# The second products of a mixture-of-experts layer: two plain-float32 column halves in place of three passes over split factors

## The chip, the cores and the metric

One core of a Trainium2 chip. The metric is the device time of one execution of the whole kernel in microseconds; the kernel before takes 1142.34 us (median of three runs, 1142.23 to 1146.08).

Engine names follow the profile: PE is TensorE's matmul, PEld its weight load, DVE VectorE, ACT ScalarE, POOL GpSimd, SP SyncE. L2860 is line 2860 of the kernel.

## The reference

The network has four steps on x of 4096 tokens by 256 columns (16 x 256 in the first phases): x += tanh(g) * layer(layernorm(x)), with an mLSTM attention, a LoRA feed-forward, a softmax attention and a mixture of experts. Only the last is touched:

```
sh = gelu(einsum('nd,sdh->snh', xf, sw1) + sb1[:, None, :])          # 2 shared experts, h = 512
shared_out = (einsum('snh,shd->nd', sh, sw2) + sb2.sum(0)) / S
topv, topi = top_k(xf @ router_w + router_b, 2)
probs = softmax(topv)
comb = einsum('nke,nk->ne', one_hot(topi, E), probs)                 # E = 8 experts
h = gelu(einsum('nd,edh->enh', xf, w1) + b1[:, None, :])
y = einsum('enh,ehd->end', h, w2) + b2[:, None, :]                   # the second product
out = shared_out + einsum('ne,end->nd', comb, y)
```

## The kernel before

The program has four phases, each with one instruction list per engine, written out by hand and tied by semaphores: the mLSTM attention (A), the feed-forward (B), the attention (C) and the mixture of experts (D, `phase_moe`). The first three, up to about 677 us, are not touched. Phase D has three parts that follow one another on every engine's queue.

`moe_route` takes the tokens in 16 chunks of 256. For a chunk it normalises the rows, transposes them, computes the router's gates, ranks the tokens of each expert, and runs the first shared expert: `hidden` (the first product and its gelu, four blocks of 128 hidden units) and `output` (the second product, L2847 to L2862). GpSimd meanwhile scatters the normalised rows to their expert's places in DRAM with 64 indirect DMAs (L2513); a scatter waits until the gelu of some chunk is done (`gelu_hi`). Toward the end the first two tiles of the next part are prepared.

`moe_experts` computes the chosen experts on 39 tiles of 256 sorted rows. `pipeline` (L89) writes out the order of a step on each engine from `ORDER`; on TensorE one step is: one block of tile i+1 (`begin`), the transposes of tile i+2 (`turn_in`, L2975), three more blocks of tile i+1 (`first`), and the second product of tile i (`second`, L3164 to L3175). Which expert a tile belongs to is known only at run time: SyncE reads its number and loads that expert's first weights (`e_raw`), GpSimd rounds them (`e_hi`, L3025), VectorE forms the rest (`e_lo`, L3090). The second weights of all eight experts lie in SBUF, split in advance into `w2_hi` and `w2_lo`, and TensorE reads the expert's number to address them. After a tile VectorE adds the bias (`de_ys`, L3133) and GpSimd scatters the rows (L3033).

`moe_combine` runs the second shared expert on the 16 chunks (`hidden`, `outputs`, L3336 to L3345) while VectorE gathers and weighs the experts' rows, adds all to x, and SyncE stores it.

Every product of the phase has float32 factors a and b. Each is split into a rounded part (hi, type fp32r) and the rest (lo), and `three_passes` (L29) adds three matmuls over them:

```
tensor.matmul(out, lhs_hi, rhs_hi, start=start, stop=False)
tensor.matmul(out, lhs_hi, rhs_lo, start=False, stop=False)
return tensor.matmul(out, lhs_lo, rhs_hi, start=False, stop=stop)
```

For the second product the left factor is the gelu's result g, so ScalarE runs each gelu twice (`g_full` in float32 and `g_hi`, L3067 and L3068), and VectorE forms `g_lo` (L3111; L2631 in the routing). A second product is 2 halves of 128 tokens by 4 blocks of 128 hidden units: 8 products of 128 x 128 by 128 x 256, 24 matmuls. The weights' own splits are `split` in `moe_route` (L2574 on ScalarE, L2718 on VectorE) and `split_last` (experts).

Plain-float32 matmuls on a part of the array's columns are already in use in phases A and C. `values` in A (L1002) weighs two heads (GH = 2) of a group (GROUPS = 4) for each of 16 sequences (B = 16), a head on 64 columns:

```
for i in range(GH):
    h = GH * g + i
    out = hvt[g % 2][SLOT * i:SLOT * (i + 1), :]
    if j == 0:
        pe.matmul(out[:, 0:S], va[u][:, 0, h, :], c_mat[:, h % CR, 0:S], start=True, stop=True)
```

The gates before it (L670, L677) do the same with two 64-column halves b = 0, 1, and `weigh_values` in C (L2118) with four heads of 32 columns.

Of the kernel before, what the change touches and what calls it, by code (L numbers as in the profile page):

```python
# [2267 lines left out]
def phase_moe(nc, x_all, tanh_g, ident, half_neg, passed, routed, router_w, router_b, w1_in, b1_in, w2_in, b2_in, out):  # L2268
# [6 lines left out]
    with ExitStack() as ctx:  # L2275
# [5 lines left out]
        class M:  # L2281
# [54 lines left out]
def moe_route(nc, S, M, ctx, sem_of, x_all, tanh_g, ident, half_neg, routed, w1_in, router_b, b1_in, w2_in, z_rows, zt_kept):  # L2336
# [36 lines left out]
    def tokens_at(u, part):  # L2373
        if u < 2:
            return routed.tokens(u, part)
        return M.w2_hi[:, TURNED_AT[u], KD * part:KD * part + KD, :]
# [6 lines left out]
    zt_in = [M.w2_hi[:, 2 + u].rearrange("p m d -> p (m d)").rearrange("p (k c t) -> p k c t", k=2, c=KD) for u in range(2)]  # L2383
# [17 lines left out]
    w2_hi, w2_lo, g_full, g_hi, g_lo = M.s2_hi, M.s2_lo, M.g_full, M.g_hi, M.g_lo  # L2401
# [9 lines left out]
    with nc.sbuf_tensor("dr_z", [P, TILES - routed.TILES, S.WIDE], F32) as z:  # L2411
        w2_raw = z[:, TILES - 2 * PT:TILES - PT, 0:D]
# [13 lines left out]
    pool_ready, act_ready = sem("pool_ready"), sem("act_ready")  # L2426
# [4 lines left out]
    hid_done, gelu_hi, gelu_full, gelu_lo = sem("hid_done"), sem("gelu_hi"), sem("gelu_full"), sem("gelu_lo")  # L2431
# [65 lines left out]
    def on_gpsimd(pool):  # L2497
# [6 lines left out]
        def scatter(i):  # L2504
# [5 lines left out]
            pool.wait_ge(gelu_hi, KF * (2 * group + 3) + apart if i > 0 else 2 * KF)  # L2510
# [37 lines left out]
    def on_scalar(act, turn_experts):  # L2548
# [8 lines left out]
        def hidden(n, m):  # L2557
            act.wait_ge(hid_done, n * KF + m + 1)
            after(act, gelu_lo, n * KF + m + 1 - GR)
            if m == 0:  # L2560
                after(act, y_done, n - 1)
            act.activation(g_full[:, m % GR, :], hid_bank(n, m)[:, 0:TOK], ACT.Gelu, bias=b1[:, E, m:m + 1]).then_inc(gelu_full, 1)
            act.activation(g_hi[n % 2][:, m, :], hid_bank(n, m)[:, 0:TOK], ACT.Gelu, bias=b1[:, E, m:m + 1]).then_inc(gelu_hi, 1)  # L2563

        def split(e):
            group = [e in experts for experts in LOADED].index(True)
            act.wait_ge(weights_loaded[group], 32)
            if e in TURNED_AT:
                turned_all(act, TURNED_AT.index(e))
            if e == 2:  # L2570
                act.wait_ge(hid_done, (CHUNKS - 1) * KF)
            if e == 3:
                act.wait_ge(hid_done, CHUNKS * KF)
            act.activation(M.w2_hi[:, e], M.w2_lo[:, e].bitcast(F32), ACT.Copy).then_inc(split_hi, 1)  # L2574
# [11 lines left out]
        act.wait_ge(shared_loaded, 16)  # L2586
        act.activation(w2_hi[:], w2_raw, ACT.Copy).then_inc(act_ready, 1)
        for h in range(CHUNKS):
            for m in range(KF):
# [4 lines left out]
                if (h, m) in SPLITS:  # L2594
                    split(SPLITS[h, m])
                if (h, m) in FIRST_TILES:
                    split_first(FIRST_TILES[h, m])
        split(2)
        act.wait_ge(diff_done, GROUPS)
        act.activation(den[:], diff[:], ACT.Exp).then_inc(exp_done, 1)  # L2600
        split(3)
        turn_experts(act)

    def on_vector(dve, turn_experts):
# [131 lines left out]
        for m in range(2):  # L2736
            hidden(0, m)
        dve.wait_ge(act_ready, 1)
        dve.tensor_tensor(w2_lo[:], w2_raw, w2_hi[:], ALU.subtract).then_inc(ready, 1)
        for h in range(CHUNKS):  # L2740
            for m in range(KF):
# [6 lines left out]
                if h >= 1 or m >= 2:  # L2748
                    hidden(h, m)
# [9 lines left out]
                if (h, m) in SPLITS:  # L2759
                    split(SPLITS[h, m])  # L2760
# [4 lines left out]
            if h == CHUNKS - 1:  # L2765
                split(2)
                split(3)
# [16 lines left out]
    def on_tensor(pe, turn_experts):  # L2784
# [31 lines left out]
        def hidden(n, m):  # L2816
# [5 lines left out]
            after(pe, gelu_hi, n * KF + m + 1 - HR)  # L2822
# [10 lines left out]
        def hidden_late(n, u):  # L2833
            pe.wait_ge(zt_loaded[u], 8 * (n - u) + (16 - 16 * ((DIRECT + 1 - u) // 2)))
            for m in range(KF):
                if isinstance(n, int) and n == MID:
                    if m < HR:
                        pe.wait_ge(gelu_hi, MID * KF - (MID * KF - 1 - m) % HR)
                    else:
                        pe.wait_ge(pos_done, GROUPS - 1)  # L2840
                else:
                    pe.wait_ge(gelu_hi, KF * n + (m + 1 - KF))
# [624 lines left out]
```

## Time and profile before

| | |
|---|---|
| median of three runs | 1142.34 us (1142.23 to 1146.08) |
| the profiled execution | 1145.97 us |
| its span in the trace | 1144.2 us |
| mean granted clock of TensorE | 0.968 of 2.4 GHz |
| TensorE busy | 1074.1 us (94%), 9246 matmuls |
| VectorE busy | 879.7 us (77%) |
| ScalarE busy | 696.4 us (61%) |
| GpSimd busy | 452.2 us (40%) |

The profile is that of one execution. A line of a timeline has the start, the time from the first start to the last end, the engine, line, operation, what it writes and reads, and how many records it joins (x4); one record of a matmul lasts about 0.28 us, because it covers its way through the pipeline, and the next begins before it has ended. Rates are therefore read from start to start. The last phase begins at about 677 us and ends at 1144: the routing to 801.5, the start of the experts to 818.45, the experts' steady tiles to 1048.2, the combination from there. The chain that ended last lies in the last two of these on TensorE alone (`d_bank`, L32 to L34).

### The profile page before, as it was taken

Reading aid. Unit: us, or ns where it says so; the run is one execution under the profiler, and the core shown is the slowest. Engines: PE = TensorE matmul, PEld = TensorE weight load, DVE = VectorE, ACT = ScalarE, POOL = GpSimd, SP = SyncE. Lnnn points to the kernel's source line nnn. Section 1 sums busy time; section 2 is a strip of 40 time slices with the busy share of each in tenths; the row PEclk is TensorE's granted clock in tenths of the full one; section 3 lists DMA queues with packets and bytes.
Section 4 is the critical chain, followed back from the end, with each engine's and each line's share of the span. In section 5 each row is a group of like instructions: output and inputs, shape, how many; then the busy total and the mean of one; then the engine's idle time right before and its main releaser. Section 6 shows DMA issues by size and latency. Waiting matters only on the chain. (4 is left out here: it accounts for less than half of the span.)

```text
span 1144.2 us, 28427 instructions
## 1 busy us (share of the span) xinstructions
PE 1074.1 (94%) x9246; PEld 927.5 (81%) x9247; DVE 879.7 (77%) x2092; ACT 696.4 (61%) x1584; POOL 452.2 (40%) x560
## 2 busy tenths in 40 slices
PE   6589988999997899999999879998899999999998
PEld 4367666889896677777777559998899999999998
DVE  8789997866676688888888748885677767766776
ACT  3589985664662576666766654476555655656554
POOL 4268874712302010212110023776566666664000
PEclk9789999999998699999999988999999999999999
DMA  9666621000006364544445016887565655554864
GB/s 322 198 230 227 223 99 57 1 0 0 0 15 112 79 144 86 113 97 102 104 96 103 14 57 226 303 315 250 172 214 175 178 171 174 177 171 164 276 223 137
DMA packets 100801, 166.14 MB, mean 145 GB/s; under 512 B 11996, under 2 KB 73276, under 8 KB 98524
## 3 DMA queue, kind: packets, MB, share of 16 engines
q1 hardware_dynamic: 93180, 145.41, 44.1%
q0 software_dynamic: 6816, 19.15, 4.6%
q8 instruction: 56, 0.92, 0.3%
q10 hardware_dynamic: 704, 0.30, 0.2%
q14 instruction: 45, 0.37, 0.1%
HBM read 104.40 MB, written 34.36 MB: 121 GB/s over the span
## 5 line engine op out<-in xcount | busy, mean ns | idle before, releaser
L1926 DVE TENSOR_REDUCE c_mx<-d_bank 128x2 f32<-128x512 f32 x256 | 164.4, 685 | 18.6 <-PE d_bank L2080 18.2
L1841 ACT ACTIVATE c_probs<-c_t 128x512 f32<-128x512 f32 x248 | 134.7, 598 | 25.2 <-PE c_t L2106 24.1
L3067 ACT ACTIVATE d_g_full<-d_bank,d_e_bias 128x256 f32<-128x256 f32 x156 | 77.1, 494 | 101.2 <-PE d_bank L34 101.1
L3033 POOL DMA_INDIRECT d_y_rows<-de_ys,de_to_row x78 | 102.5, 1315 | 70.4 <-DVE de_ys L3133 55.9
L1767 POOL CAST c_ct_hi<-c_c_raw 128x512 fp32r<-128x512 f32 x15 | 9.2, 611 | 209.7 <-PE c_misc L34 209.7
L32 PE MATMUL d_bank<-de_zt_hi,d_e_hi 128*128 128x256 f32 x312 | 90.5, 290 | 1.3 <-DVE de_zt_lo L2965 1.3
L34 PE MATMUL d_bank<-d_w_hi,d_g_lo 128*128 x312 | 88.4, 283 | 0.0
L32 PE MATMUL d_bank<-d_w_hi,d_g_hi 128*128 x312 | 88.3, 283 | 0.0
L33 PE MATMUL d_bank<-d_w_lo,d_g_hi 128*128 x312 | 88.3, 283 | 0.0
L34 PE MATMUL d_bank<-de_zt_hi,d_e_lo 128*128 128x256 f32 x312 | 87.7, 281 | 0.0
L33 PE MATMUL d_bank<-de_zt_lo,d_e_hi 128*128 128x256 f32 x312 | 87.4, 280 | 0.0
L3068 ACT ACTIVATE d_g_hi<-d_bank,d_e_bias 128x256 fp32r<-128x256 f32 x156 | 77.9, 499 | 0.0
L32 PE MATMUL d_bank<-d_s_hi,d_g_hi 128*128 128x256 f32 x256 | 73.8, 288 | 0.0
L34 PE MATMUL d_bank<-d_s_hi,d_g_lo 128*128 128x256 f32 x256 | 73.3, 286 | 0.0
L33 PE MATMUL d_bank<-d_s_lo,d_g_hi 128*128 128x256 f32 x256 | 73.2, 286 | 0.0
L2106 PEld LDWEIGHTS c_t<-c_qt,c_kt 50*128 50x128 f32 x496 | 38.0, 190 | 42.1 <-ACT c_probs L1841 20.4
L1504 PE MATMUL b_y<-b_w,b_g_hi 128*128 128x288 f32 x256 | 70.3, 301 | 0.4 <-DVE b_g_lo L1337 0.4
L2118 PE MATMUL c_o<-c_probs,c_va 128*32 128x256 f32 x1024 | 69.4, 389 | 1.0 <-ACT c_probs L1841 1.0
L1505 PE MATMUL b_y<-b_w,b_g_lo 128*128 128x288 f32 x256 | 68.9, 296 | 0.0
L2106 PE MATMUL c_t<-c_qt,c_kt 50*128 50x256 f32 x496 | 63.8, 337 | 5.2 <-ACT c_probs L1841 4.1
L842 ACT ACTIVATE a_decay<-a_mb,a_tok_all 128x256 f32<-128x256 f32 x128 | 64.0, 500 | 5.2 <-POOL a_mb_late L785 3.9
L3111 DVE TENSOR_TENSOR d_g_lo<-d_g_full,d_g_hi 128x256 fp32r<-128x256 f32 x156 | 61.3, 432 | 7.0 <-ACT d_g_hi L3068 5.2
(438 smaller groups left out, 3722.8 us busy)
## 6 DMA issues: line engine op xcount, KB each, us to landing
d_e_raw<-in_w SPq DMA_DIRECT2D x39, 514.0 KB, 3.6
a_mb<-a_maxima SPq DMA_DIRECT2D x15, 1024.0 KB, 6.5
d_w_hi<-d_zt_kept SPq DMA_DIRECT2D x26, 512.0 KB, 3.9
d_z_in<-d_z_rows SPq DMA_DIRECT2D x39, 272.0 KB, 2.8
c_kt<-c_k_hi SPq DMA_DIRECT2D x64, 128.0 KB, 3.1
c_qt<-c_q_hi SPq DMA_DIRECT2D x64, 128.0 KB, 3.7
d_w_lo<-d_y_rows SPq DMA_DIRECT2D x16, 512.0 KB, 4.6
d_zt_kept<-d_w_hi SPq DMA_DIRECT2D x20, 256.0 KB, 3.2
```

Of the source, the lines that this page charges most:

```text
L32: tensor.matmul(out, lhs_hi, rhs_hi, start=start, stop=False)
L33: tensor.matmul(out, lhs_hi, rhs_lo, start=False, stop=False)
L34: return tensor.matmul(out, lhs_lo, rhs_hi, start=False, stop=stop)
L1504: pe.matmul(y[t][:, 0:WIDE], g_hi[:, m, cols], w2[:, m, :], start=(m == 0), stop=False)
L1505: return pe.matmul(y[t][:, 0:WIDE], g_lo[:, m, cols], w2[:, m, :], start=False, stop=(m == KF - 1))
L1841: act.activation(probs[h % PR][:], t_bank(n, p, k), ACT.Exp).then_inc(exp_done, 1)
L1926: dve.tensor_reduce(mx[n % 2][:, :, k, p:p + 1], s_ps[h % SB], AX.X, ALU.max).then_inc(max_done, 1)
L2106: mm = pe.matmul(t_bank(n, p, k)[:, i, :], kt[u][rows, p, i * P:(i + 1) * P], qt[u][rows, p, :], start=True, stop=True)
L2118: mm = pe.matmul(o_ps[OSLOT * i:OSLOT * (i + 1), g % 2, :], va[n % R][:, j, h, :], probs[(n * H + h) % PR][:, j, :], start=(j == 0), stop= ...
L3033: pool.indirect_dma_start(y_rows, bass.IndirectOffsetOnAxis(ap=to_row[r][:, t:t + 1], axis=0), ys[r % 2][:, t, :], None).then_inc(stored[r ...
L3067: act.activation(g_full[:, m, :], hid[m][:, 0:TOK], ACT.Gelu, bias=bias[u][:, m:m + 1]).then_inc(gelu_full, 1)
L3068: act.activation(g_hi[u][:, m, :], hid[m][:, 0:TOK], ACT.Gelu, bias=bias[u][:, m:m + 1]).then_inc(gelu_hi, 1)
```

## The change

In all three parts the second product is made by `by_halves`: for each of its 8 products two plain-float32 matmuls, one for tokens 0 to 63 on the array's columns 0 to 63, one for tokens 64 to 127 on columns 64 to 127, each with the same 256 columns moving. That is 16 matmuls where there were 24.

The factors are no longer split. ScalarE runs each gelu once, into `g` (float32); VectorE's `g_lo` goes; all splits of the second weights go, with their buffers. `w2` holds the experts' second weights as they were loaded. TensorE no longer reads the expert's number in `second`; instead VectorE, after it has copied out tile i, reads the number of tile i+2 and copies that expert's 128 x 1024 weights within SBUF into one of two buffers `w2_now` (`copy_w2`). The copies for tiles 0 and 1 come first on VectorE's queue for the experts, behind the routing's last `output`. The second shared expert's weights are loaded near the start of the experts' part straight to their place. GpSimd's scatters in the routing wait for the same count of gelus as before.

```diff
+def by_halves(tensor, out, lhs, rhs, start, stop):
+    for cols in (slice(0, P // 2), slice(P // 2, P)):
+        mm = tensor.matmul(out[cols], lhs[:, cols], rhs, start=start, stop=stop)
+    return mm
...
         # moe_route, on_scalar (the same in moe_experts and moe_combine)
-            after(act, gelu_lo, n * KF + m + 1 - GR)
             if m == 0:
                 after(act, y_done, n - 1)
-            act.activation(g_full[:, m % GR, :], hid_bank(n, m)[:, 0:TOK], ACT.Gelu, bias=b1[:, E, m:m + 1]).then_inc(gelu_full, 1)
-            act.activation(g_hi[n % 2][:, m, :], hid_bank(n, m)[:, 0:TOK], ACT.Gelu, bias=b1[:, E, m:m + 1]).then_inc(gelu_hi, 1)
+            act.activation(g[n % 2][:, m, :], hid_bank(n, m)[:, 0:TOK], ACT.Gelu, bias=b1[:, E, m:m + 1]).then_inc(gelu_done, 1)
...
-        def split(e):
...
-            act.activation(M.w2_hi[:, e], M.w2_lo[:, e].bitcast(F32), ACT.Copy).then_inc(split_hi, 1)
...
         # moe_route, on_vector
-        def hidden(n, m):
-            dve.wait_ge(gelu_hi, n * KF + m + 1)
-            dve.wait_ge(gelu_full, n * KF + m + 1)
-            dve.tensor_tensor(g_lo[n % 2][:, m, :], g_full[:, m % GR, :], g_hi[n % 2][:, m, :], ALU.subtract).then_inc(gelu_lo, 1)
...
-        def split(e):
-            dve.wait_ge(split_hi, ALL_SPLITS.index(e) + 1)
-            dve.tensor_tensor(M.w2_lo[:, e], M.w2_lo[:, e].bitcast(F32), M.w2_hi[:, e], ALU.subtract).then_inc(split_lo, 1)
...
         # moe_route, on_tensor, output
-                    mm = three_passes(pe, y[:, t, :], (g_hi[u][:, m, cols], g_lo[u][:, m, cols]),
-                                      (w2_hi[:, m, :], w2_lo[:, m, :]), m == 0, m == KF - 1)
+                    mm = by_halves(pe, y[:, t, :], g[u][:, m, cols], w2[:, m, :], m == 0, m == KF - 1)
...
         # moe_experts, on_vector
+        def copy_w2(i, u):
+            e = dve.value_load(M.tiles_at[:, 0, bass.ds(i, 1)], min_val=0, max_val=E - 1)
+            dve.tensor_copy(M.w2_now[u][:], M.w2[:, bass.ds(e, 1)].rearrange("p e m d -> p (e m) d")).then_inc(w2_copied, 1)
...
-            dve.wait_ge(y_done, i + 1)
-            after(dve, stored[u], T * before_last(i, u))
+            alone(dve, y_done, i + 1, passed)
+            alone(dve, stored[u], T * before_last(i, u), passed)
...
+            if not isinstance(i, int) or i + AHEAD < S.PAIR_TILES:
+                copy_w2(i + AHEAD, u)
...
+        for i in range(AHEAD):
+            copy_w2(i, i)
...
         # moe_experts, on_tensor, second
-            e = pe.value_load(M.tiles_at[:, 0, bass.ds(i, 1)], min_val=0, max_val=E - 1)
+            pe.wait_ge(w2_copied, i + 1)
...
-                    hi, lo = [w[:, bass.ds(e, 1), m, :].rearrange("p e f -> p (e f)") for w in (M.w2_hi, M.w2_lo)]
-                    mm = three_passes(pe, y_ps[u][:, t, :], (g_hi[u][:, m, cols], g_lo[u][:, m, cols]), (hi, lo), m == 0, m == KF - 1)
+                    mm = by_halves(pe, y_ps[u][:, t, :], g[u][:, m, cols], M.w2_now[u][:, m, :], m == 0, m == KF - 1)
...
         # moe_combine, on_tensor, outputs
-                    mm = three_passes(pe, out_y, (g_hi[u][:, m, cols], g_lo[u][:, m, cols]),
-                                      (w2_hi[:, m, :], w2_lo[:, m, :]), m == 0, m == KF - 1)
+                    mm = by_halves(pe, out_y, g[u][:, m, cols], w2[:, m, :], m == 0, m == KF - 1)
```

TensorE's order at the start of a second product in the experts, before (a row is the line, the operation, what it writes and reads, and rows by columns; `d_bank` are the PSUM banks, `d_w_hi` and `d_w_lo` the split second weights):

```order
L3165 TENSOR_LOAD d_tiles_at
L3165 ISA x2
L32 ISA
L32 MATMUL d_bank<-d_w_hi,d_g_hi 128x256
L33 REGISTER_ALU
L33 MATMUL d_bank<-d_w_lo,d_g_hi 128x256
L34 MATMUL d_bank<-d_w_hi,d_g_lo 128x256
```

And the same place of the change, from the first product's last rows to the next transposes:

```order
L32 MATMUL d_bank<-de_zt_hi,d_e_hi 128x256
L33 MATMUL d_bank<-de_zt_lo,d_e_hi 128x256
L34 MATMUL d_bank<-de_zt_hi,d_e_lo 128x256
L40 MATMUL d_bank<-d_w_now,d_g 64x256 x16
L32 MATMUL d_bank<-de_zt_hi,d_e_hi 128x256
```

The read of the number and 24 full-width passes have become 16 matmuls of 64 columns, with rounded passes of the first products on both sides.

VectorE's order where the experts begin, before (`de_to_row` are the rows of a tile that GpSimd's scatter and the next loads wait for):

```order
L2636 SCALAR_TENSOR_TENSOR x_all<-d_bank,d_half_tanh,x_all 128x512
L3101 TENSOR_TENSOR de_chosen<-d_z_in,d_tile_expert 128x2
L3104 TENSOR_TENSOR de_chosen<-d_z_in,de_chosen 128x2
L3106 TENSOR_TENSOR de_to_row<-de_chosen,d_spare_rows 128x2
L3111 TENSOR_TENSOR d_g_lo<-d_g_full,d_g_hi 128x256
L2965 TENSOR_TENSOR de_zt_lo<-d_bank,de_zt_hi 128x512
```

and in the change:

```order
L2617 SCALAR_TENSOR_TENSOR x_all<-d_bank,d_half_tanh,x_all 128x512
L3068 TENSOR_LOAD d_tiles_at
L3068 ISA x2
L3069 ISA
L3069 COPY d_w_now<-d_w 128x1024
L3068 TENSOR_LOAD d_tiles_at
L3068 ISA x2
L3069 ISA
L3069 COPY d_w_now<-d_w 128x1024
L3060 TENSOR_TENSOR de_chosen<-d_z_in,d_tile_expert 128x2
L3063 TENSOR_TENSOR de_chosen<-d_z_in,de_chosen 128x2
L3065 TENSOR_TENSOR de_to_row<-de_chosen,d_spare_rows 128x2
```

Two reads of an expert's number and two copies have come between the routing's last addition to x and the selection of the rows, and `d_g_lo` is gone.

The order of TensorE's gates in phase A, which the change leaves as it is (`ag_tz` takes transposes):

```order
L658 MATMUL ag_tz_0<-ident,ag_z 128x128 x4
L658 MATMUL ag_tz_1<-ident,ag_z 128x128 x4
L670 MATMUL ag_g<-ag_kt,ag_wg 64x256 x4
L677 MATMUL ag_g<-a_qt_all,ag_wg 64x256 x4
L658 MATMUL ag_tz_0<-ident,ag_z 128x128 x4
```

Between two sets of transposes the program issues four matmuls of L670 and four of L677.

## Rows read from the trace of the kernel before

**Rows 1.** Windows: us, then busy of PE, PEld, DVE, ACT, POOL, clock, DMA share, GB/s

```profile
697.40:797.70 100.30, 99.30 (x862) 98.68 (x861) 80.56 (x320) 56.97 (x134) 71.66 (x72) 1.00 0.85 290
...
802.30:805.70 3.40, 3.40 (x18) 3.40 (x17) 1.43 (x3) 1.85 (x2) 0.00 (x0) 0.50 0.69 184
...
818.45:1048.20 229.75, 229.72 (x1945) 229.72 (x1945) 164.36 (x374) 131.47 (x334) 142.45 (x149) 1.00 0.58 177
1048.20:1140.30 92.10, 92.06 (x770) 91.86 (x768) 65.88 (x149) 48.31 (x128) 3.57 (x4) 1.00 0.64 215
```

**Rows 2.** Timeline of PE over one tile of the experts

```profile
960.52 0.60 PE L2975 MATMUL d_bank<-ident,d_z_in 128*128 128x128 f32 x4
...
963.07 0.28 PE L32 MATMUL d_bank<-d_w_hi,d_g_hi 128*128 x1
...
965.95 0.28 PE L32 MATMUL d_bank<-de_zt_hi,d_e_hi 128*128 128x256 f32 x1
...
966.65 0.60 PE L2975 MATMUL d_bank<-ident,d_z_in 128*128 128x128 f32 x4
```

**Rows 3.** Timeline of PE in phase A, where 64-column products are made

```profile
121.33 0.65 PE L1002 MATMUL a_hvt<-a_c_mat,a_va 128*64 128x256 f32 x4
121.82 0.39 PE L1004 MATMUL a_hvt<-a_c_mat,a_va 128*64 128x128 f32 x4
122.04 0.60 PE L1002 MATMUL a_hvt<-a_c_mat,a_va 128*64 128x256 f32 x4
122.47 0.39 PE L1004 MATMUL a_hvt<-a_c_mat,a_va 128*64 128x128 f32 x4
122.79 0.48 PE L987 MATMUL b_banks<-a_qt_all,a_kt 32*128 32x256 f32 x2
...
125.03 0.49 PE L1012 MATMUL a_hp<-ident,a_ot 128*128 128x128 f32 x3
125.45 0.65 PE L1002 MATMUL a_hvt<-a_c_mat,a_va 128*64 128x256 f32 x4
```

**Rows 4.** Groups of PE over the whole span: records, then busy us and mean ns

```profile
L33 PE MATMUL d_bank<-d_w_lo,d_g_hi 128*128 x312 | 88.3, 283 | 0.0
...
L1002 PE MATMUL a_hvt<-a_c_mat,a_va 128*64 128x256 f32 x256 | 41.9, 407 | 0.7 <-POOL a_va L792 0.4 <-ACT a_ot L837 0.3
```

**Rows 5.** Timeline of PE at phase A's gates, between two sets of transposes

```profile
22.32 1.08 PE L670 MATMUL ag_g<-ag_kt,ag_wg 128*64 128x256 f32 x8
23.23 1.03 PE L677 MATMUL ag_g<-a_qt_all,ag_wg 128*64 128x256 f32 x8
```

**Rows 6.** Timeline of PE in phase C, where 32-column products are made

```profile
504.84 1.07 PE L2118 MATMUL c_o<-c_probs,c_va 128*32 128x256 f32 x16
505.84 0.39 PE L2106 MATMUL c_t<-c_qt,c_kt 50*128 50x256 f32 x2
```

**Rows 7.** Groups of DVE over the whole span: busy us, mean ns, idle before and releaser

```profile
L3090 DVE TENSOR_TENSOR d_e_lo<-d_e_raw,d_e_hi 128x1024 fp32r<-128x1024 f32 x37 | 45.7, 1235 | 4.9 <-POOL d_e_hi L3025 4.9
L3133 DVE TENSOR_TENSOR de_ys<-d_bank,de_out_bias 128x512 f32<-128x512 f32 x39 | 27.0, 692 | 50.9 <-PE d_bank L34 47.5 <-issue 3.2
...
L213 DVE TENSOR_SCALAR b_w_raw<-b_w_raw,b_inv 128x2048 f32<-128x2048 f32 x2 | 2.6, 1282 | 0.0
```

**Rows 8.** Timeline of DVE behind the second product of rows 2

```profile
966.96 0.69 DVE L3133 TENSOR_TENSOR de_ys<-d_bank,de_out_bias 128x512 f32<-128x512 f32 x1 [1.44 <-PE d_bank L34]
```

**Rows 9.** Timelines of POOL and PE at the end of the routing

```profile
796.03 0.96 POOL L2513 DMA_INDIRECT d_z_rows<-dr_z,dr_pos_i  x1 [0.30 <-issue]
...
801.57 0.65 PE L2975 MATMUL d_bank<-ident,d_z_in 128*128 128x128 f32 x4 [3.83 <-DMA d_z_in<-d_z_rows]
...
806.43 0.28 PE L32 MATMUL d_bank<-de_zt_hi,d_e_hi 128*128 128x256 f32 x1
```

**Rows 10.** Chain of waits at the start of the experts, in order of time

```profile
806.63 0.75 DVE x_all L2636
...
818.48 0.38 PE d_bank L32
```

More of the change, by code:

```diff
@@ L2375, in tokens_at @@
             return routed.tokens(u, part)
-        return M.w2_hi[:, TURNED_AT[u], KD * part:KD * part + KD, :]
+        return M.turned[:, TURNED_AT[u], KD * part:KD * part + KD, :]
     def turned_all(engine, u):
@@ L2382, in moe_route @@
     zt_hi, zt_lo = [tokens_at(u, 0) for u in range(ZR)], [tokens_at(u, 1) for u in range(ZR)]
-    zt_in = [M.w2_hi[:, 2 + u].rearrange("p m d -> p (m d)").rearrange("p (k c t) -> p k c t", k=2, c=KD) for u in range(2)]
+    zt_in = [M.turned[:, 2 + u].rearrange("p m d -> p (m d)").rearrange("p (k c t) -> p k c t", k=2, c=KD) for u in range(2)]
     w1_hi, w1_lo = routed.w1_hi, routed.w1_lo
@@ L2411, in moe_route @@
     with nc.sbuf_tensor("dr_z", [P, TILES - routed.TILES, S.WIDE], F32) as z:
[L2412 removed]
+        pass
     zt_ps = [M.banks[4 + u][:].rearrange("p (c t) -> p c t", c=KD) for u in range(2)]
@@ L2735, in on_vector @@
         stats_part(2)
[L2736 to L2739, printed above, removed]
         for h in range(CHUNKS):
@@ L2934, in moe_experts @@
     LAST_TILE = S.PAIR_TILES - 1
-    kept_at = [first_kept[:], M.e_hi[1][:], M.e_lo[1][:]] + [M.w2_hi[:, 3 + n % 2].rearrange("p m d -> p (m d)") for n in range(3, S.CHUNKS)]
+    kept_at = [first_kept[:], M.e_hi[1][:], M.e_lo[1][:]] + [M.turned[:, 3 + n % 2].rearrange("p m d -> p (m d)") for n in range(3, S.CHUNKS)]
     z_loaded, w_loaded = [sem(f"z_loaded{u}") for u in range(2)], [sem(f"w_loaded{u}") for u in range(2)]
@@ L3133, in second @@
             dve.tensor_tensor(ys[u][:], y_ps[u], out_bias[:, bass.ds(e, 1), :].broadcast_to([P, T, D]), ALU.add).then_inc(y_copied, 1)
-            if isinstance(i, int) and i == LAST_TILE - 1:
-                split_last(1, M.s2_lo, s2_raw, M.s2_hi)
-        pipeline(dve, S.PAIR_TILES, ORDER, {"begin": begin, "split_w": split_w, "turn_in": turn_in, "first": first, "second": second}, per=OR)
+            if not isinstance(i, int) or i + AHEAD < S.PAIR_TILES:
+                copy_w2(i + AHEAD, u)
+        dve.wait_ge(route.tables_done, 1)
+        for loaded in route.weights_loaded:
+            dve.wait_ge(loaded, 32)
+        for i in range(AHEAD):
+            copy_w2(i, i)
+        pipeline(dve, S.PAIR_TILES, ORDER, {"split_w": split_w, "turn_in": turn_in, "second": second}, per=OR)
     def on_tensor(pe):
@@ L3144, in hidden @@
         def hidden(i, u, m):
-            after(pe, gelu_hi, KF * (i - 1) + m + 1)
+            after(pe, gelu_done, KF * (i - 1) + m + 1)
             for c in range(KD):
@@ L3200, in moe_combine @@
     kept, kept_loaded = experts.kept_at, experts.kept_loaded
-    b1, w1_hi, w1_lo, w2_hi, w2_lo = M.b1, M.s1_hi, M.s1_lo, M.s2_hi, M.s2_lo
-    g_full, g_hi, g_lo = M.g_full, M.g_hi, M.g_lo
-    rows = [M.w2_lo[:, u].bitcast(F32) for u in range(RR)]
+    b1, w1_hi, w1_lo, w2 = M.b1, M.s1_hi, M.s1_lo, M.s2
+    g = M.g
+    rows = [M.w2[:, u] for u in range(RR)]
     hid = M.banks[0:HR]
@@ L3252, in on_scalar @@
     def on_scalar(act):
-        act.wait_ge(experts.gelu_lo, KF * S.PAIR_TILES)
         act.wait_ge(experts.y_done, S.PAIR_TILES)
@@ L3275, in probabilities @@
             chain(dve.tensor_tensor(second, first, route.den[:], ALU.mult))
-        def hidden(n):
-            for m in range(KF):
-                dve.wait_ge(gelu_hi, n * KF + m + 1)
-                dve.wait_ge(gelu_full, n * KF + m + 1)
-                dve.tensor_tensor(g_lo[n % 2][:, m, :], g_full[:, m % GR, :], g_hi[n % 2][:, m, :], ALU.subtract).then_inc(gelu_lo, 1)
         def weigh_one(n, k, t):
@@ L3310, in on_vector @@
         for n in range(CHUNKS):
-            hidden(n)
             if n == 0:
@@ L3327, in hidden @@
             for m in range(KF):
-                after(pe, gelu_hi, n * KF + m + 1 - HR)
+                after(pe, gelu_done, n * KF + m + 1 - HR)
                 cols = slice(m * P, (m + 1) * P)
@@ L3353, in on_tensor @@
             if n == 1:
-                pe.wait_ge(experts.last_lo, 2)
+                pe.wait_ge(experts.second_loaded, 16)
                 pe.wait_ge(experts.y_copied, S.PAIR_TILES)
```

113 lines of the change are left out of this document (36 added, 77 removed).

## Prediction

> **What bounds the kernel now.** First the windows of the last phase [rows 1]. In the experts' stage TensorE is busy 229.72 of 229.75 us, in the combination 92.06 of 92.10, both at clock 1.00 (2.4 GHz); of the 229.75 VectorE fills 164.36, ScalarE 131.47, GpSimd 142.45. So in these two stages only the length of TensorE's own work counts, and work that the change takes from other engines gives nothing there. Then the timeline of one tile [rows 2]: the second product starts at 963.07, the next tile's first product at 965.95, so 24 matmuls take 2.88 us, 0.12 each. The whole tile, from transposes to transposes, is 960.52 to 966.65 = 6.13.
>
> **The price of a plain-float32 matmul on half the columns** stands in this trace already, in untouched phases, and everything hangs on counting it rightly. Phase A weighs its values with plain float32, 128 rows by 64 columns, 256 columns moving, on columns 0 to 63 and 64 to 127 in turn: the changed form. The trace has 256 records of it [rows 4], but the program issues 128: 16 sequences, 4 groups, 2 heads. **A plain-float32 matmul leaves two records.** Phase A's gates say the same: the order in the section on the change has x4 and x4 between two sets of transposes, the trace x8 and x8 [rows 5]. (A rounded pass leaves one: the 312 records of `d_w_lo,d_g_hi` [rows 4] are 39 tiles of 8.) So the x4 at 122.04 [rows 3] is one pair of halves, and the next line begins at 122.47: **0.43 us a pair**. The gates' two pairs, 22.32 to 23.23, take 0.91 with their start-up [rows 5]. The clock was full: four transposes take 0.11 more than three (0.60 in rows 2, 0.49 in rows 3), so one takes 0.11 in either place. The halves do run beside each other: in phase C 16 records, 8 matmuls of 32 columns, take 504.84 to 505.84 [rows 6], 0.125 each, where one of 64 columns costs 0.215. But sharing the array out brings no more than one whole array's worth of work in 0.43.
>
> Changing form costs a little more [rows 3]. From the last of three transposes (begun at 125.03 + 2 x 0.11) to the first pair at 125.45 are 0.20 us in place of 0.11: +0.09. The first pair after a change takes 121.33 to 121.82 = 0.49: +0.06. Leaving, the 128-column pair at 122.47 takes 0.32, to 122.79, where the one at 121.82 took 0.22: +0.10. Together 0.25 a product, and I take that, from the same form; the ends are zero (should rounded neighbours not need it) and 0.35 (both sides dearer by some half).
>
> One product after the change: 8 pairs x 0.43 + 0.25 = **3.69 us against 2.88: +0.81**. At no cost of changing it is +0.56, at 0.35 +0.91.
>
> The Trainium skill, page "FP8 and Floating Point Precision", section "TensorE Precision Notes", states that true FP32 is four passes through the array. With the 0.12 us of a pass in rows 2 that would be an estimate of 0.48 a pair, some 0.4 more a product, and a time near 1224. The trace agrees with a price well above two passes, but measures 0.43, and that is what the sum uses.
>
> **Part by part.**
> *Experts.* 38 of the 39 products lie in that window (1945 matmuls by 52 a tile is 37.4, a few records missing), with no idle time to take them in: 38 x 0.81 = +30.8. What is removed is hidden under TensorE: four `d_g_lo` a tile on VectorE, four second gelus on ScalarE, TensorE's read of the expert's number. Added to VectorE is one copy of 128 x 1024 a tile, with a read of the number. No row shows it. Half of the one-operand 128 x 2048 is 0.64, a two-operand 128 x 1024 costs 1.24 [rows 7]: the price lies between. At the dear end VectorE's tile is 1.0 from the product's end (965.95) to `de_ys` at 966.96 [rows 8], 0.69 for that, 2.0 for read and copy, 1.24 for the split and 0.69 for a low part of the same size: 5.6 us, under TensorE's 6.13 + 0.81 = 6.94. What queues behind the copy is the split for a tile that TensorE begins a whole product later. So the copy costs nothing; without that cover 5.6 would set the step, still the smaller. The waits that now stand alone order the same things as before.
>
> *Combination.* 16 products, back to back with 16 hidden parts, no idle time: 16 x 0.81 = +13.0. The last lies on the path too, as the final additions wait for it.
>
> *Routing.* From output 0, in the window from 697.40, to its loop's end TensorE is busy 99.30 of 100.30 us [rows 1]; the loop ends at 801.57 - 3.83 = 797.7 [rows 9]. It holds 15 outputs: +12.2, ending at 809.9. GpSimd's 64 scatters end with the one at 796.03, and their rows are loaded back by 801.57 [rows 9]. The last ones wait for gelus of chunk 13 at most, whose block TensorE runs two and a half chunks (some 14 us) before its loop ends; ten us later is still about 793, so the scatters stay where they are. TensorE therefore no longer sits idle 3.83 us for the loaded rows. What followed that wait goes as well: from 802.30 to 805.70 the clock was 0.50 (1.2 GHz) [rows 1], and transposes and output 15 took 801.57 to 806.43 = 4.86 [rows 9]. After the change they take 0.5 + 3.69 and end at 814.0: +7.6.
>
> *Start-up of the experts.* The chain goes from VectorE's x_all at 806.63 over small selections, SyncE's loads, GpSimd's cast and VectorE's low part to TensorE at 818.48 [rows 10]. The two first copies now stand between x_all and the selections: two times 0.64 to 1.24, and 0.5 to 0.8 for the read, 2.3 to 4.1. I take 2.8, near the one-operand row, since a copy has one operand. The extra 0.81 of the first of the 39 products lies beside this chain. Late next are the row selection, the loads behind it, and tile 2's first product: 7.6 + 2.8 = +10.4. Low end: no cost of changing and cheap copies, 7.6 - 16 x 0.25 + 2.3 = +5.9. High end: 7.6 + 16 x 0.1 + 4.1, and 2 us if the longer idle time halves the clock again as after 797.7: +15.3.
>
> Sum: 10.4 + 30.8 + 13.0 = **+54.2**. The profiled execution took 1145.97 (span 1144.2), 3.6 above the median of the runs, 1142.34, and near the highest of them. On it the sum gives 1200; on the median, which a comparison goes by, 1196.5, say **1196 us**. Low: 5.9 + 54 x 0.56 = 36, so 1178. High: 15.3 + 54 x 0.91 = 64, so 1207.
>
> **Rivals.**
> 1. *Faster: a pair in 0.22.* If two records that start together were the pair, a product would be 8 x 0.215 + 0.25 = 1.97, so -0.91. For it: a row of x4 does not say whose halves its records are. Against: the counts, twice over [rows 4, 5]. Experts 38 x 0.91 = 34.6 and combination 15 x 0.91 = 13.7 less (the last one's tail stays VectorE's), routing at most 3 less, as GpSimd's scatters then set its end: about 1092. It decides below (2.88 - 0.25) / 8 = 0.33 a pair. Chance 0.05. The Trainium skill, page "TensorEngine Tiling (Array Packing)", section "Theoretical Speedup", gives up to twofold for a dimension of at most 64; here both are 128, and rows 6 show a gain only for narrow matmuls that share one array's time.
> 2. *Changing form is free* between rounded matmuls. For it: my rows have transposes and row tiles as neighbours. Against: every change of form in rows 3 costs. 1178 to 1183. Chance 0.17.
> 3. *The start-up grows*: copies at 1.24, reads at 0.8, an idle TensorE and a halved clock. For it: what followed the 3.83 us of idle time [rows 1, 9]. Against: few us are at stake. 1200 to 1207. Chance 0.16.
> 4. *Nothing happens*, the longer product being hidden. It needs idle time on TensorE that rows 1 don't have. Chance 0.01.
>
> **How the numbers follow.** My own case, 1183 to 1200, has 0.61. The range, 1178 to 1207, takes in cases 2 and 3 and leaves out 1. A difference of 0.5% (5.7 us) is about what a measurement here can tell from none: faster 0.05, same 0.01, slower 0.94.
>
> **What would show it.** In the profile after, the 16 matmuls of a product leave 32 records; the product lasts 3.6 to 3.8 us and the tile 6.9; TensorE has no idle time in experts and combination; VectorE's idle time before `de_ys` grows beyond the 50.9 us of rows 7; the wait of 3.83 us before the first transposes is gone. Wrong would be a tile of 5.2 us (rival 1), or idle time on TensorE in the steady tiles, which would mean that another engine sets them.

## The result and the profile after

The changed kernel takes 1198.21 us (median of 8 runs, 1195.50 to 1202.54), the kernel before 1142.35 us in the same comparison. The ratio is 1.0489, 95% interval 1.0466 to 1.0513: slower by 4.9%. The forecast was 1196 us, slower, with a range of 1178 to 1207. The profiled execution of the change took 1195.71 us (span 1194.0).

First the groups of PE of the change, over the whole span:

```profile
L40 PE MATMUL d_bank<-d_w_now,d_g 128*64 128x256 f32 x1248 | 143.1, 382 | 0.0
...
L40 PE MATMUL d_bank<-d_s,d_g 128*64 128x256 f32 x1024 | 117.3, 382 | 0.0
```

1248 records are 39 tiles of 32, 1024 are 32 shared products of 32. The program issues 16 matmuls a product, so a plain-float32 matmul leaves two records, as rows 4 and 5 had it.

Then the timeline of PE over one tile of the experts, for [rows 2]:

```profile
961.49 0.60 PE L2940 MATMUL d_bank<-ident,d_z_in 128*128 128x128 f32 x4
...
963.93 0.28 PE L34 MATMUL d_bank<-de_zt_hi,d_e_lo 128*128 128x256 f32 x1
964.14 3.67 PE L40 MATMUL d_bank<-d_w_now,d_g 128*64 128x256 f32 x32
967.75 0.39 PE L32 MATMUL d_bank<-de_zt_hi,d_e_hi 128*128 128x256 f32 x1
967.98 0.28 PE L33 MATMUL d_bank<-de_zt_lo,d_e_hi 128*128 128x256 f32 x1
...
968.57 0.60 PE L2940 MATMUL d_bank<-ident,d_z_in 128*128 128x128 f32 x4
```

The product lasts from 964.14 to 967.75 = 3.61 us where [rows 2] had 2.88. It begins 0.21 after the rounded pass before it (0.12 between two such passes), and behind it the first rounded pass takes 0.23. The tile is 968.57 - 961.49 = 7.08 us in place of 6.13.

The windows of the last phase, cut at the same events as in the table below (us, then busy of PE, PEld, DVE, ACT, POOL, clock, DMA share, GB/s):

```profile
672.92:689.05 16.13, 13.61 (x86) 13.50 (x87) 12.36 (x45) 7.25 (x13) 6.72 (x22) 0.68 0.61 198
689.05:800.30 111.25, 111.25 (x982) 89.09 (x981) 54.36 (x257) 36.06 (x72) 67.64 (x72) 1.00 0.83 281
800.30:804.49 4.19, 4.19 (x39) 2.62 (x37) 1.44 (x2) 1.88 (x2) 2.72 (x4) 1.00 0.00 0
804.49:819.19 14.70, 12.34 (x91) 10.43 (x89) 7.28 (x15) 4.96 (x10) 7.02 (x11) 0.88 0.36 111
819.19:1083.93 264.74, 264.74 (x2251) 207.06 (x2249) 136.88 (x256) 90.26 (x185) 142.21 (x146) 1.00 0.50 153
1083.93:1194.00 110.07, 106.28 (x898) 82.13 (x896) 40.63 (x86) 30.40 (x64) 2.91 (x4) 1.00 0.55 182
```

And the same stretches before, of which [rows 1] had some:

```profile
677.48:697.46 19.98, 16.09 (x87) 15.71 (x87) 15.46 (x52) 10.64 (x22) 6.90 (x22) 0.57 0.52 175
697.46:797.60 100.14, 99.14 (x862) 98.62 (x861) 80.40 (x320) 56.81 (x134) 71.66 (x72) 1.00 0.85 290
797.60:806.43 8.83, 5.00 (x30) 4.86 (x29) 4.33 (x6) 5.47 (x7) 0.00 (x0) 0.81 0.59 178
806.43:818.48 12.05, 9.77 (x82) 9.39 (x81) 7.17 (x16) 7.13 (x18) 8.79 (x11) 1.00 0.54 169
818.48:1048.20 229.72, 229.72 (x1945) 229.72 (x1945) 164.33 (x374) 131.47 (x334) 142.42 (x149) 1.00 0.58 177
1048.20:1144.20 96.00, 92.06 (x770) 91.86 (x768) 66.52 (x150) 48.31 (x128) 3.57 (x4) 1.00 0.62 209
```

| stretch | before | after | moved | forecast |
|---|---|---|---|---|
| first gates to output 0 | 19.98 | 16.13 | -3.9 | 0 |
| to the end of output 14 | 100.14 | 111.25 | +11.1 | +12.2 |
| wait, transposes, output 15 | 8.83 | 4.19 | -4.6 | -4.6 |
| to tile 2's first product | 12.05 | 14.70 | +2.7 | +2.8 |
| experts | 229.72 | 264.74 | +35.0 | +30.8 |
| combination and end | 96.00 | 110.07 | +14.1 | +13.0 |
| sum | 466.72 | 521.08 | +54.4 | +54.2 |

The table begins at the first gates, at 677.48 before and 672.92 after. The phases ahead of them, which the change leaves as they are, took 4.56 us less in this execution of the change; over all the profiled executions here they end between 672.92 and 678.35. So the two spans differ by 49.8 us where the last phase differs by 54.4 and the medians by 55.9.

VectorE's busy time in the experts fell from 164.33 to 136.88 us and ScalarE's from 131.47 to 90.26, and TensorE is busy every microsecond of both. What left the other engines bought nothing there. TensorE lost its 3.83 us wait of [rows 9], and VectorE now waits 114.1 us in front of `de_ys` where it was 50.9 in [rows 7], 70.2 of it behind TensorE (47.5). The groups of DVE after have:

```profile
L3084 DVE TENSOR_TENSOR de_ys<-d_bank,de_out_bias 128x512 f32<-128x512 f32 x39 | 27.0, 692 | 114.1 <-PE d_bank L40 70.2 <-issue 43.9
```

### The profile page after: what moved, and what is told of

Read it like the earlier page. It is cut to its first block and busy times, and to the rows that moved or that the text cites. A ratio compares the mean times of both kernels' runs of the same rounds, so it can differ in the third digit from the quotient of the medians.

```text
span 1194.0 us, 28151 instructions
## 1 busy us (share of the span) xinstructions
PE 1132.7 (95%) x9814; PEld 879.9 (74%) x9814; DVE 794.1 (67%) x1837; ACT 607.4 (51%) x1290; POOL 448.1 (38%) x560
## 5 line engine op out<-in xcount | busy, mean ns | idle before, releaser
L3029 ACT ACTIVATE d_g<-d_bank,d_e_bias 128x256 f32<-128x256 f32 x156 | 74.1, 475 | 177.1 <-PE d_bank L34 172.8
L40 PE MATMUL d_bank<-d_w_now,d_g 128*64 128x256 f32 x1248 | 143.1, 382 | 0.0
L40 PEld LDWEIGHTS d_bank<-d_w_now,d_g 128*64 128x64 f32 x1248 | 86.3, 137 | 44.6
L40 PE MATMUL d_bank<-d_s,d_g 128*64 128x256 f32 x1024 | 117.3, 382 | 0.0
L3084 DVE TENSOR_TENSOR de_ys<-d_bank,de_out_bias 128x512 f32<-128x512 f32 x39 | 27.0, 692 | 114.1 <-PE d_bank L40 70.2
L40 PEld LDWEIGHTS d_bank<-d_s,d_g 128*64 128x64 f32 x1024 | 70.8, 137 | 35.8 <-issue 0.2
L32 PE MATMUL d_bank<-de_zt_hi,d_e_hi 128*128 128x256 f32 x312 | 95.3, 306 | 0.4 <-DVE de_zt_lo L2930 0.4
L32 PEld LDWEIGHTS d_bank<-de_zt_hi,d_e_hi 128*128 128x128 f32 x312 | 59.7, 191 | 15.2 <-issue 14.6
L3213 ACT ACTIVATE d_g<-d_bank,d_b 128x256 f32<-128x256 f32 x64 | 30.4, 475 | 75.8 <-PE d_bank L34 75.8
L32 PE MATMUL d_bank<-d_turned,d_sw_hi 128*128 128x256 f32 x216 | 64.3, 298 | 0.0
```

The lines of the kernel that those rows point to most:

```text
L40: mm = tensor.matmul(out[cols], lhs[:, cols], rhs, start=start, stop=stop)
L3029: act.activation(g[u][:, m, :], hid[m][:, 0:TOK], ACT.Gelu, bias=bias[u][:, m:m + 1]).then_inc(gelu_done, 1)
```

## The experiments

Ratios are to the kernel before; the change has 1.0489.

**e1: whole width.** One matmul in place of the two halves.

```diff
-    for cols in (slice(0, P // 2), slice(P // 2, P)):
-        mm = tensor.matmul(out[cols], lhs[:, cols], rhs, start=start, stop=stop)
-    return mm
+    return tensor.matmul(out, lhs, rhs, start=start, stop=stop)
```

> Each second product as 8 plain-float32 matmuls over all 128 columns, not 16 over halves; all else of the change kept. Theory: a plain-float32 matmul of 256 columns occupies the whole array for 0.43 us however its columns are shared out, and the 0.25 to 0.35 us on top are the price of changing to halves and back. Then the product takes 8 x 0.43 = 3.45 us, the tile 6.7 us (7.08 with halves, 6.13 before), and the time is 1198 - 70 x 0.35 = about 1173 us. Rival 1: the halves running beside each other do save time, so that whole columns take longer: a tile above 7.1 us and a time above 1198 us, up to 1440 us if two halves beside each other cost half of a whole one. Rival 2: the price on top belongs to the type and not to the sharing of columns: tile 7.08, time 1198 us.

Measured: 1181.32 us, ratio 1.0330 [1.0298, 1.0362]; its profiled execution has a span of 1171.7. The timeline of PE over one tile of e1:

```profile
963.54 0.60 PE L2938 MATMUL d_bank<-ident,d_z_in 128*128 128x128 f32 x4
...
965.99 0.28 PE L34 MATMUL d_bank<-de_zt_hi,d_e_lo 128*128 128x256 f32 x1
966.11 3.62 PE L39 MATMUL d_bank<-d_w_now,d_g 128*128 128x256 f32 x16
969.37 0.47 PE L32 MATMUL d_bank<-de_zt_hi,d_e_hi 128*128 128x256 f32 x1
969.68 0.28 PE L33 MATMUL d_bank<-de_zt_lo,d_e_hi 128*128 128x256 f32 x1
...
970.27 0.60 PE L2938 MATMUL d_bank<-ident,d_z_in 128*128 128x128 f32 x4
```

The 8 whole matmuls leave 16 records. The tile is 6.73 us, and the product begins 0.12 after its neighbour, with no gap. The next pass is recorded 3.26 us after the product's start but lasts 0.31 to the one behind it, in place of 0.12; together that is 3.57, or 8 x 0.43 and one pass. So of the 0.95 us that the halves cost a tile, 0.60 is plain float32 itself (8 x 0.43 = 3.44 for 2.88, +0.56) and 0.35 the change to half columns and back. The theory held for the tile. The time fell by 17 us between the medians and by 22 between the two profiled spans, where 25 were expected.

**e2: quarters.** `by_halves` over four quarters of 32 columns.

```diff
-    for cols in (slice(0, P // 2), slice(P // 2, P)):
+    for c in range(4):
+        cols = slice(P // 4 * c, P // 4 * (c + 1))
```

> Each second product as 32 plain-float32 matmuls over quarters of 32 columns. Theory: four quarters beside each other take the 0.43 us of two halves, as in phase C; product and tile as with halves (7.08 us), time 1198 us within 4 us. Rival: finer sharing makes the array faster in proportion (a quarter row in half the time): product 2.1 us, tile 5.4 us or what another engine sets, time near 1090 us.

Measured: 1202.44 us, ratio 1.0509 [1.0482, 1.0535], not to be told from the halves. The timeline of PE in e2:

```profile
961.40 0.60 PE L2941 MATMUL d_bank<-ident,d_z_in 128*128 128x128 f32 x4
...
964.06 3.66 PE L41 MATMUL d_bank<-d_w_now,d_g 128*32 128x256 f32 x64
...
968.47 0.60 PE L2941 MATMUL d_bank<-ident,d_z_in 128*128 128x128 f32 x4
```

64 records in the time of the 32 above, and a tile of 7.07 us. Finer sharing buys nothing: four quarters take what two halves take.

**e3: halves in blocks.** Four matmuls in a row on one half, then four on the other; the three callers now hand over the factors of all four at once (not shown).

```diff
-    for cols in (slice(0, P // 2), slice(P // 2, P)):
-        mm = tensor.matmul(out[cols], lhs[:, cols], rhs, start=start, stop=stop)
+    for cols in (slice(0, P // 2), slice(P // 2, P)):
+        for m in range(len(lhs)):
+            mm = tensor.matmul(out[cols], lhs[m][:, cols], rhs[m], start=(m == 0), stop=(m == len(lhs) - 1))
...
```

> The same 16 half-width matmuls, but four in a row on columns 0 to 63 and then four on 64 to 127, not in turn. Theory: the halves run beside each other only where neighbours in the queue lie on different halves, so a row of four on one half runs one after another at 0.43 us each: product 16 x 0.43 + 0.3 = 7.2 us, tile 10.5 us, time 1198 + 70 x 3.4 = about 1435 us. Rival: what starts together are the two records of one matmul, each half as long; then the order does not matter: product 3.8 us, tile 7.08 us, 1198 us. A part of it (the queue reaching over two or three matmuls) would lie between.

Measured: 1271.31 us, ratio 1.1100 [1.1068, 1.1131]. The timeline of PE in e3:

```profile
967.22 4.70 PE L41 MATMUL d_bank<-d_w_now,d_g 128*64 128x256 f32 x32
971.85 0.39 PE L32 MATMUL d_bank<-de_zt_hi,d_e_hi 128*128 128x256 f32 x1
```

The product takes 4.63 us: neither 3.6 nor 7.2. The rival falls, since with two records of one matmul beside each other the order could not matter: what overlaps are matmuls on different halves, and their order in the queue decides how much. But my 7.2 was wrong too. The timelines of e3 and of the change, cut off 0.92 us after the product's start, count the records that have begun by then:

```profile
967.22 1.29 PE L41 MATMUL d_bank<-d_w_now,d_g 128*64 128x256 f32 x5
```

```profile
964.14 1.29 PE L40 MATMUL d_bank<-d_w_now,d_g 128*64 128x256 f32 x9
```

Five records are two matmuls and the start of a third, on one half alone, where the change has begun nine on both. Up to 969.05, another 0.91 us, e3 begins seven more, and only the last four of its 32 come one by one again, after 970.89. By these counts the second half begins in e3 while the first still has the fourth matmul of its block to begin, and about 0.9 us at each end of the product are left to one half.

**e4: three rounded passes in the changed kernel.** `by_halves` issues the same full-width rounded matmul three times; `g` and `w2_now` have the rounded type, and the first weights stand in for the second ones in routing and combination (not shown). The low parts are left out, so this measures the form alone and does not compute the layer.

```diff
-    for cols in (slice(0, P // 2), slice(P // 2, P)):
-        mm = tensor.matmul(out[cols], lhs[:, cols], rhs, start=start, stop=stop)
-    return mm
+    tensor.matmul(out, lhs, rhs, start=start, stop=False)
+    tensor.matmul(out, lhs, rhs, start=False, stop=False)
+    return tensor.matmul(out, lhs, rhs, start=False, stop=stop)
...
```

> The change with its matmuls put back to 24 rounded passes over 128 columns: three times the same rounded factors; the low parts are left out, and in routing and combination the first weights stand in for the second ones as the moving factor. All that the change took from VectorE, ScalarE and GpSimd stays away, and its copies stay. Theory: the form of the matmuls alone makes the change slower; tile 6.13 us, combination as before, and against the kernel before only the routing's start is faster by some 4 us and a wait of 1 us is gone; time 1134 to 1141 us. Rival: the copies or their waits cost part of the 0.95 us a tile: tile above 6.3 us and a time above 1146 us.

Measured: 1139.36 us (10 runs) against 1143.65, ratio 0.9955 [0.9939, 0.9972]. The timeline of PE in e4, two tiles' transposes:

```profile
963.08 0.60 PE L2940 MATMUL d_bank<-ident,d_z_in 128*128 128x128 f32 x4
969.23 0.60 PE L2940 MATMUL d_bank<-ident,d_z_in 128*128 128x128 f32 x4
```

The tile is 6.15 us, as before, with VectorE's copies in it. So the form of the matmuls is the whole loss, and all that the change took from the other engines, less what its copies cost, is worth some 4 us. The trace shows them in the routing: the experts' first transposes come 116.7 us after the first gates, where they came after 124.1, and part of that goes again in the start-up behind it (14.0 us to tile 2's first product, for 12.05).

**e5: the first copies later.** `copy_w2(0)` and `copy_w2(1)` move from in front of the experts' loop to behind the row selections of tile 1.

```diff
-        for i in range(AHEAD):
-            copy_w2(i, i)
...
+            if isinstance(i, int) and i == AHEAD - 1:
+                for first_tile in range(AHEAD):
+                    copy_w2(first_tile, first_tile)
```

> The change with its two first copies of weights moved on VectorE behind the row selections of tiles 0 and 1. In the profile of the change TensorE waits 0.41 and 1.95 us in the start-up of the experts, and tile 2's first product begins 14.7 us after the routing's last one (12.05 before). Theory: the two copies with their reads stand in the chain there; without them the 14.7 shrink to between 12.3 and 12.7 us, TensorE's waits go, everything after is TensorE's own work: 1196 us. Rival: the loads behind the selections are late by themselves, the copies lie beside them: 14.7 stays, 1198 us.

Measured: 1198.10 us, ratio 1.0476 [1.0444, 1.0508], not to be told from the change, so the 2 us expected do not show in the time. In the trace the stretch is 12.43 us in place of 14.70, as expected, but only half of it by the expected way. The timelines of PE before, in the change and in e5, the wait for tile 2's rows:

```profile
811.56 0.63 PE L2975 MATMUL d_bank<-ident,d_z_in 128*128 128x128 f32 x4 [0.98 <-DMA d_z_in<-d_z_rows]
```

```profile
811.36 0.80 PE L2940 MATMUL d_bank<-ident,d_z_in 128*128 128x128 f32 x4 [1.95 <-DMA d_z_in<-d_z_rows]
```

```profile
810.45 0.63 PE L2940 MATMUL d_bank<-ident,d_z_in 128*128 128x128 f32 x4 [1.40 <-DMA d_z_in<-d_z_rows]
```

These transposes begin 5.13 us into the stretch before (from 806.43), 6.87 in the change (from 804.49) and 5.65 in e5 (from 804.80). So the copies' new place brings them 1.22 us earlier, near the two copies' 1.4 (0.70 each, at e6). The windows tell the rest: first the whole stretch in e5, where the change had a clock of 0.88 (above), then from these transposes to tile 2's first product, in the change and in e5:

```profile
804.80:817.23 12.43, 10.60 (x90) 8.83 (x88) 6.55 (x13) 4.95 (x10) 5.26 (x8) 1.00 0.43 131
```

```profile
811.36:819.19 7.83, 7.83 (x55) 6.30 (x55) 3.65 (x5) 2.02 (x4) 5.34 (x8) 0.78 0.47 163
```

```profile
810.45:817.23 6.78, 6.35 (x54) 4.75 (x54) 2.39 (x3) 2.02 (x4) 3.60 (x5) 1.00 0.55 190
```

The clock stayed at 1.00 in e5. In the change TensorE ran at half clock for 3.4 us, from 0.3 us behind its wait of 1.95 us on, and that is the other 1.05 us. The length of the wait does not decide it: in e1 TensorE waited 2.05 us at the same place, and its clock stayed at 1.00.

```profile
806.60 0.63 PE L2938 MATMUL d_bank<-ident,d_z_in 128*128 128x128 f32 x4 [2.05 <-DMA d_z_in<-d_z_rows]
```

```profile
806.60:813.33 6.73, 6.21 (x39) 5.45 (x39) 2.39 (x3) 2.02 (x4) 3.60 (x5) 1.00 0.57 188
```

**e6: the copies doubled.** `w2_now` gets twice the room and each copy writes 128 x 2048; TensorE reads the first half of it (not shown).

```diff
-            dve.tensor_copy(M.w2_now[u][:], M.w2[:, bass.ds(e, 1)].rearrange("p e m d -> p (e m) d")).then_inc(w2_copied, 1)
+            dve.tensor_copy(M.w2_now[u][:].rearrange("p e m d -> p e (m d)"), M.w2[:, bass.ds(e, 1)].rearrange("p e m d -> p (e m) d").broadcast_to([P, 2, KF * D])).then_inc(w2_copied, 1)
```

> The change with each copy of an expert's weights twice as long (128 x 2048, the second half into space that nothing reads). Theory: the copy is hidden in the steady tiles: tile 7.08 us as in the change, VectorE busier by some 0.6 us a tile; only the two copies in the start-up count, +1.2 us, 1199 us. Rival: the copies are part of the tile's 0.95 us (through VectorE's queue, or by holding up GpSimd's scatters): tile 7.2 to 7.7 us and 1204 to 1222 us.

Measured: 1199.04 us, ratio 1.0486 [1.0451, 1.0520]. The groups of DVE, the copy in the change (whole span) and in e6 (steady tiles):

```profile
L3069 DVE COPY d_w_now<-d_w 128x1024 f32 x39 | 27.2, 699 | 6.5 <-issue 3.1
```

```profile
L3069 DVE COPY d_w_now<-d_w 128x2048 f32 x37 | 45.5, 1229 | 6.1 <-issue 2.6
```

The timeline of PE in e6, two tiles' transposes:

```profile
965.79 0.60 PE L2940 MATMUL d_bank<-ident,d_z_in 128*128 128x128 f32 x4
972.86 0.60 PE L2940 MATMUL d_bank<-ident,d_z_in 128*128 128x128 f32 x4
```

The tile stays at 7.07 to 7.08 us, and tile 2's first product comes after 15.79 us in place of 14.70: +1.1, the two longer copies. In the steady tiles the copy is hidden.

**e7: VectorE's start filled again.** Three subtractions of no use, as long as what the change took away there.

```diff
         stats_part(2)
+        for m in range(2):
+            dve.tensor_tensor(M.w2_now[0][:, m, :], x_all[:, 0, :], x_all[:, 1, :], ALU.subtract)
+        dve.tensor_tensor(M.w2_now[1][:], x_all[:, 0:KF, :], x_all[:, KF:2 * KF, :], ALU.subtract)
```

> The change with three subtractions of no use put where VectorE had its low parts and the split of the shared weights at the start of the routing (two of 128 x 256, one of 128 x 1024, about 2.1 us). In the profiles output 0 begins 19.98 us after the first gates before the change, 16.1 after it. Theory: that work on VectorE alone delayed the first chunks: output 0 goes back to 18 to 20 us, with a longer stretch at half clock, and the time to 1200 to 1202 us. Rival: ScalarE's second gelus and its copy of the shared weights made the delay: output 0 stays at 16 to 17 us, 1198 us.

Measured: 1203.09 us, ratio 1.0523 [1.0487, 1.0560], an interval that overlaps the change's. Output 0 begins after 17.55 us, below the 18 to 20 expected. The timelines of PE before and in e7 have one wait that the change had lost:

```profile
686.57 0.60 PE L2802 MATMUL d_bank<-d_rw,d_w_hi 128*128 128x16 f32 x2 [1.37 <-DVE d_w_hi L2626]
```

```profile
685.80 0.59 PE L2771 MATMUL d_bank<-d_rw,d_turned 128*128 128x16 f32 x2 [1.37 <-DVE d_turned L2612]
```

That 1.37 us is VectorE's. The other 2.5 us of the 3.9 belong to the clock: TensorE is busy 16.09 us there before, 13.65 in e7 and 13.61 in the change, on the same matmuls, and the clock's mean in this stretch is 0.57 before, 0.71 in e7, 0.68 in the change, and 0.76 in e5, which has the change's own instructions there and reaches output 0 after 14.44 us. How long TensorE stays at half clock at this place differs between executions of the same work, so it is not shown that the change had a part in it.

**e8 and e9: the kernel before with its routing's start in another order.** Both keep the three passes and all arithmetic. e8 moves VectorE's start work behind the first chunk's norm; e9 also puts low parts of chunks 1 and 2 behind the choice and ranking of experts. The diff is e8's.

```diff
         stats_part(2)
-        for m in range(2):
-            hidden(0, m)
-        dve.wait_ge(act_ready, 1)
-        dve.tensor_tensor(w2_lo[:], w2_raw, w2_hi[:], ALU.subtract).then_inc(ready, 1)
...
+                    if h == 0 and m == 2:
+                        hidden(0, 0)
+                        hidden(0, 1)
                     hidden(h, m)
...
+                if h == 0 and m == 3:
+                    dve.wait_ge(act_ready, 1)
+                    dve.tensor_tensor(w2_lo[:], w2_raw, w2_hi[:], ALU.subtract).then_inc(ready, 1)
```

> The kernel before with two low parts and the split of the shared weights moved on VectorE from in front of the routing's loop to behind the first chunk's turned rows and norm. Nothing else is changed; three passes as before. Theory: output 0 begins 16.5 to 18 us after the first gates in place of 19.98, and the time is 2 to 3.5 us below the kernel before (ratio 0.997 to 0.998). Rival 1: what is moved is late at its new place (output 0 waits for the low parts): no gain or a loss of 1 us. Rival 2: GpSimd's scatters set the routing's end, so that an earlier output 0 gives nothing: no difference.

> The kernel of the last run (three passes, VectorE's start work moved) and on top of it VectorE's low parts of chunk 1 put behind the choice of the experts, and the first two of chunk 2 behind the first ranking, so that GpSimd's 64 scatters can begin earlier. In the profiles the first scatter begins 29.6 us after the first gates before, 27.8 with the start work moved, 24.5 in the change; TensorE waits 3.8 to 3.9 us for the scattered rows at the routing's end in the first two. Theory: the scatters, back to back, set the routing's end, so the first one at about 25.5 us brings the first transposes of the experts from 124.1 to 120 or 121 us after the first gates; 1139 to 1140 us, ratio 0.997. Rival: the later low parts hold up ScalarE's gelus and with them TensorE's first products or the scatters: no gain, ratio 0.999 to 1.002.

Measured: e8 1142.05 us, ratio 0.9995 [0.9970, 1.0020]; e9 1144.92 us, ratio 1.0000 [0.9979, 1.0021]. Neither shows a gain. In e8 output 0 begins after 16.26 us, without the 1.37 us wait, so VectorE alone had made that wait; but the first transposes of the experts come only 2.2 us earlier (121.9 after the first gates for 124.1), since TensorE still waits there, as the timeline of PE in e8 has it:

```profile
797.69 1.11 PE L2977 MATMUL d_bank<-ident,d_z_in 128*128 128x128 f32 x4 [3.90 <-DMA d_z_in<-d_z_rows]
```

In e9 the first scatter began 27.46 us after the first gates, not at 25.5, and that wait was 3.83. An order with an earlier scatter was not found.

No version that computes the whole result beat the kernel before by more than can be measured.

## Why the prediction was right

*What bounds the kernel.* Right. e6 doubles VectorE's copies and e4 takes the matmul form back, and the tile follows TensorE alone: 7.08 and 6.15.

*The price of a pair, 0.43 us, and two records a matmul.* Right, and the step on which the sign hung. Rival 1, a pair in 0.22, would have given a tile of 5.2. e1 shows why halving does not help: a whole matmul takes the 0.43 us of a pair of halves. e3 shows that what starts together are different halves.

*The cost of changing form, 0.25.* The mechanism was right, the size too small: e1 puts it at 0.35, the upper end that I kept for the range. I counted the entry (+0.09), the first pair (+0.06) and the exit (+0.10). The tile shown above has them: the entry is 0.21 for 0.12, and the product's 3.61 is 0.17 above 8 x 0.43. The piece I left out is the first rounded pass behind the product, 0.23 in place of 0.12. This term is most of the experts' miss, +35.0 for +30.8 (0.92 a product), and with it the combination's, +14.1 for +13.0 (0.88). Rival 2, changing form for nothing, falls.

*Routing.* Here the sum was 5 us too high, and that hid the other miss: the total agreed to 0.2 us because two errors of opposite sign met, which is luck. I gave the removal of VectorE's work no gain where TensorE waits for VectorE, at the first chunks; 1.37 us of the 3.9 us there is that (e7, e8); the rest is the clock, which the change is not shown to have moved. Of the 15 outputs, +11.1 for +12.2, 0.98 us is a further wait of TensorE for VectorE's part of the turned rows (L2626, at 740.12 before) that has gone; the remaining +12.1 is 0.81 an output, less than in the experts. A part of the reason is in the traces: outputs 0 to 4 stand between gates and transposes, where a product took 2.95 us already before (697.46 to 700.41) and not 2.88. With both its neighbours such an output costs 0.78 more after the change, one between rounded passes 0.92. Counted like this over all 15 it makes 12.7; the other 0.6 stays open.

*The wait for the scattered rows.* Right: 8.83 to 4.19, with the half clock behind it gone.

*Start-up of the experts.* The size (+2.7 for +2.8) was right, its parts were not, so this too is luck. Tile 2's transposes begin 1.74 us later in the stretch than before, where I had 2.8 for the copies and their reads; e5 takes 1.22 of it away. A copy costs 0.70 (the group shown at e6), near the one-operand row. The other 0.91 came behind these transposes with the half clock, which I had put into rival 3.

*The four passes.* The Trainium skill's page "FP8 and Floating Point Precision", section "TensorE Precision Notes", has true FP32 as four passes. The trace agrees in kind: one whole matmul of 256 columns takes 0.43 us (e1), close to four of a rounded pass's 0.12. Taken as four passes, which is an estimate by that page, one is 0.43 / 4 = 0.108 us, a little shorter than a rounded one, and by that the rule's 1224 us was too high.

*Sharing out the array.* The Trainium skill's page "TensorEngine Tiling (Array Packing)", section "Theoretical Speedup", gives up to twofold for a dimension of at most 64. For a product that is 128 wide no run here shows a gain: whole 6.73 us a tile, halves 7.08, quarters 7.07.

## What to carry to other kernels

Before you replace a multi-pass product, count records against issued instructions in a place of the same kernel that already uses the new form: here 256 records for 128 matmuls turned an apparent gain of 0.9 us a product into a loss of 0.8. Then compare the two forms alone: three rounded passes take 3 x 0.12 = 0.36 us here, one plain-float32 matmul over the whole array 0.43 (e1). Sharing out the array's columns helps narrow products that would leave columns idle ([rows 6]); a product that fills the array only pays for the change of form, at both ends, here 0.35 us for 8 products. And look for a gain of removed work only where the bounding engine waits for the engine that loses it.

## What was not expected of the hardware

Sixteen half-width matmuls take 3.61 us when the halves alternate and 4.63 in blocks of four, not 7.2: in blocks, one half has no work for only about 0.9 us at each end. Whole-width plain-float32 matmuls follow a rounded pass with no gap (0.12), while half-width ones open one (0.21). And the half clock came behind a TensorE wait of 1.95 us in the change but not behind 2.05 us in e1, at the same place of like start-ups.
